# The output projection between two attentions, on integers and in two halves

### What does this kernel compute?

```python
def _dyn_quant(x):                      # one scale for each token
    s = jnp.maximum(jnp.max(jnp.abs(x), axis=-1, keepdims=True) / 127.0, EPS)
    q = jnp.clip(jnp.round(x / s), -127.0, 127.0)
    return (q, s)

def _w8a8_linear(x, w, b):
    qx, sx = _dyn_quant(x)
    qw, sw = _quant_weight(w)
    y = jnp.einsum('bnc,oc->bno', qx, qw) * (sx * sw[:, 0])
    return y + b

o = attn @ v                            # cross attention, 16 heads
x = x + _w8a8_linear(o, wo, bo)
# the layer behind it
h0 = _layernorm(x)                      # residual of that layer
h = _rms(h0, ln_w)                      # what wq, wk, wv read
...
x = x + (h0 + attention @ wo + experts)
```

### What does the change do?

The projection between the attentions takes the rounded integers, and the tokens go in two halves:

- Integers: a token's rounded numbers (with the rounding constant still added) are transposed, and ACT's eviction subtracts the constant by its bias. There are no low halves and no dequantising pass; a tile takes four matmuls. The token's scale is applied where the projection is added to x (`wdq`).
- Halves: the first half's maximum, scaling and rounding stand in DVE's program between the last units of the last batch; the second half's come after it. PE turns and projects one half after the other, into banks of their own. Statistics, roots and normalisation go half by half.
- The bias is added to x by POOL in two instructions, in the last batch, behind the low half of the keys and before the cuts of the last four experts.
- The residual `xn` is made by POOL, behind its two roots and its clearing instructions; DVE waits for it where the second attention's output is first added.

```diff
@@ POOL
             for b in range(B):
                 cross_k_lo(b)
+                if b == B - 1:
+                    for c in range(2):
+                        ts = slice(c * TC, (c + 1) * TC)
+                        nc.gpsimd.tensor_tensor(x[:, ts, :], x[:, ts, :], bo[:, :].unsqueeze(1).broadcast_to([P, TC, D]),
+                                                ALU.add).then_inc(pool_added, 1)
                 for n in range(sum(CUT_WITH[:b]), sum(CUT_WITH[:b + 1])):
...
-            root_of_both()
-            root_layernorm(3)
+            for c in range(2):
+                root_of_both(c)
...
             for t in range(TB):
                 nc.gpsimd.memset(kb2[t][:, :, 1, :], 0.0).then_inc(kb_zeroed, 1)
+            residual()
@@ residual, on POOL
+                pool.wait_ge(rstd_ready, 5)
+                link(nc.gpsimd.tensor_scalar(shifted[:, :], meanvar[:, :, 1], LN_EPS, 0.0, ALU.add, ALU.add))
+                link(nc.gpsimd.tensor_tensor(rstd[:, :], shifted[:, :], half_neg[:, :], ALU.pow))
+                for t in range(T):
+                    nc.gpsimd.tensor_scalar(xn[:, t, :], x[:, t, :], meanvar[:, t, 0:1], rstd[:, t:t + 1],
+                                            ALU.subtract, ALU.mult).then_inc(residual_made, 1)
@@ ACT
-            split_hi(2, None)
+            for c in range(CHUNKS):
+                for k in range(KB):
+                    act.wait_ge(blocks_transposed, 8 + c * KB + k + 1)
+                    nc.scalar.activation(xt_hi[:, k, c * CHUNK:(c + 1) * CHUNK], ps[:, 4 * c + k, :], ACT.Identity,
+                                         bias=neg_round[:, 0:1], scale=1.0).then_inc(xt_hi_ready, 1)
@@ DVE, new functions
+            def o_maximum(c):
+                vec.wait_ge(x_normed, (c + 1) * TC + 1)
+                link(nc.vector.tensor_reduce(amax[:, ts], work[:, ts, :], AX.X, ALU.max, apply_absolute_value=True))
+            def o_scale(c):
+                link(nc.vector.tensor_scalar(dq[:, ts], amax[:, ts], 1.0 / 127, Q8_EPS, ALU.mult, ALU.max))
+                nc.vector.tensor_scalar(wdq[:, ts], dq[:, ts], 1.0 / WS, None, ALU.mult)
+                link(nc.vector.reciprocal(recip[:, ts], dq[:, ts]))
+            def o_scaled(first, end):
+                for t in range(first, end):
+                    last = nc.vector.tensor_scalar(work[:, t, :], work[:, t, :], recip[:, t:t + 1], 127.0,
+                                                   ALU.mult, ALU.min)
+                link(last)
+            def o_rounded(c):
+                for t in range(c * TC, (c + 1) * TC):
+                    last = nc.vector.tensor_scalar(work[:, t, :], work[:, t, :], -127.0, INT_ROUND, ALU.max, ALU.add)
+                last.then_inc(src_ready, 1)
+            def add_projected(c):
+                vec.wait_ge(pool_added, T + c + 1)
+                for t in range(c * TC, (c + 1) * TC):
+                    vec.wait_ge(xo_out, t // 2 * 2 + 2)
+                    nc.vector.scalar_tensor_tensor(x[:, t, :], ps[:, 4 * c + 2 + t % TC // 2, (t % 2) * D:(t % 2) * D + D],
+                                                   wdq[:, t:t + 1], x[:, t, :], ALU.mult, ALU.add).then_inc(xo_added, 1)
...
+            def both_norms(c):
+                vec.wait_ge(rstd_ready, 4 + c)
...
@@ DVE, last batch of the cross attention
                     nc.vector.tensor_copy(xpt[:, u % 2, 0, :], ps[:, 4, :]).then_inc(x_pt, 1)
+                    if not more and u == XU - 3:
+                        o_maximum(0)
+                    if not more and u == XU - 2:
+                        o_scale(0)
+                        o_scaled(0, 2)
+                if not more:
+                    o_scaled(2, TC)
+                    o_rounded(0)
@@ DVE, behind it
-            q8(work, work, T, amax, recip, dq, src_ready)
-            link(nc.vector.tensor_tensor(x[:, :, :], x[:, :, :], bo[:, :].unsqueeze(1).broadcast_to([P, T, D]), ALU.add))
-            split_lo(2, None)
...
+            o_maximum(1)
+            o_scale(1)
+            o_scaled(TC, T)
+            o_rounded(1)
+            add_projected(0)
+            add_projected(1)
+            both_norms(0)
+            both_norms(1)
             split_lo(3, ln_w)
...
-            for t in range(T):
-                last = nc.vector.tensor_scalar(xn[:, t, :], x[:, t, :], meanvar[:, t, 0:1], rstd[:, t:t + 1],
-                                               ALU.subtract, ALU.mult)
-            link(last)
@@ DVE, second attention's output
             def add_attention(b):
+                vec.wait_ge(residual_made, T)
@@ PE
-            transpose_tokens(2, work)
...
+            def turn_rounded(c):
+                if c == 0:
+                    pe.wait_ge(x_masked, B * XU)
+                else:
+                    pe.wait_ge(x_normed, T + 1)
+                pe.wait_ge(src_ready, 4 + c + 1)
...
+            for c in range(CHUNKS):
+                turn_rounded(c)
+                project_o(c)
+            transpose_tokens(3, work)
```

More of the change, by code:

```diff
@@ L429, in build @@
         kb_zeroed = sem("kb_zeroed")
+        residual_made = sem("residual_made")
         v_ready = sem("v_ready")
@@ L727, in _ @@
                 pool.wait_ge(fp8_scaled, t + 1)
-                nc.gpsimd.tensor_tensor(x[:, t, :], x[:, t, :], work[:, t, :], ALU.add).then_inc(fp8_added, 1)
+                nc.gpsimd.tensor_tensor(x[:, t, :], x[:, t, :], work[:, t, :], ALU.add).then_inc(pool_added, 1)
             root_layernorm(1)
@@ new lines, in add_projected @@
+            def add_projected(c):
[4 more added lines that the diff above has]
+                                                   wdq[:, t:t + 1], x[:, t, :], ALU.mult, ALU.add).then_inc(xo_added, 1)
+                    if t % TC:
+                        vec.wait_ge(xo_added, t)
+                        stat(t - 1, x)
+                vec.wait_ge(xo_added, (c + 1) * TC)
+                stat((c + 1) * TC - 1, x)
+                vec.wait_ge(stat_made, 3 * T + (c + 1) * TC)
+                for t in range(c * TC, (c + 1) * TC):
+                    last = nc.vector.bn_aggr(meanvar[:, t, :], stats[:, t, :])
+                last.then_inc(stats_ready, 1)
@@ L1291, in _ @@
+            def both_norms(c):
+                vec.wait_ge(rstd_ready, 4 + c)
+                for t in range(c * TC, (c + 1) * TC):
+                    last = nc.vector.tensor_scalar(work[:, t, :], x[:, t, :], meanvar[:, t, 0:1], rstd2[:, t:t + 1],
+                                                   ALU.subtract, ALU.mult)
+                last.then_inc(src_ready, 1)
             layernorm(1, src_ready, lambda: ternary(0))
@@ L1931, in _, with project_o @@
             cross_attend(B - 1, False)
-            transpose_tokens(2, work)
-            pe.wait_ge(xt_ready, 12)
-            for t in range(T):
-                rows = slice(t * P, (t + 1) * P)
-                if t >= 4:
-                    pe.wait_ge(xo_added, t - 3)
-                products(ps[:, 4 + t % 4, 0:D],
-                         [((xt_hi[:, k, rows], xt_lo[:, k, rows]), (xwo_hi[:, k, :], xwo_lo[:, k, :]))
-                          for k in range(KB)]).then_inc(xo_out, 1)
-            pe.wait_ge(xo_added, T)
-            transpose_tokens(3, work)
-            pe.wait_ge(xt_ready, 16)
+            def turn_rounded(c):
[4 more added lines that the diff above has]
+                pe.wait_ge(src_ready, 4 + c + 1)
+                for k in range(KB):
+                    for t in range(TC):
+                        last = nc.tensor.transpose(ps[:, 4 * c + k, t * P:(t + 1) * P],
+                                                   work[:, c * TC + t, k * P:(k + 1) * P], ident[:, :])
+                    last.then_inc(blocks_transposed, 1)
+            def project_o(c):
+                pe.wait_ge(xt_hi_ready, 8 + (c + 1) * KB)
+                for t in range(c * TC, (c + 1) * TC):
+                    rows = slice(t * P, (t + 1) * P)
+                    n = 0
+                    for k in range(KB):
+                        for w in (xwo_hi, xwo_lo):
+                            last = mm(ps[:, 4 * c + 2 + t % TC // 2, (t % 2) * D:(t % 2) * D + D], xt_hi[:, k, rows],
+                                      w[:, k, :], start=(n == 0), stop=(n == 3))
+                            n += 1
+                    last.then_inc(xo_out, 1)
+            for c in range(CHUNKS):
+                turn_rounded(c)
+                project_o(c)
+            transpose_tokens(3, work)
+            pe.wait_ge(xt_ready, 12)
             pe.wait_ge(fw_ready, FW)
```

52 lines of the change are left out of this document (19 added, 33 removed).

### What did one profiled run look like?

One profiled execution on the slowest core, in us unless ns is written; L12 is line 12 of the kernel. 1 busy time (PEld: TensorE's weight loads), 2 busy tenths in 40 slices (PEclk: granted clock), 3 DMA queues, 4 the chain that ended last, 5 costly groups with the idle time before them and its releaser, 6 DMA issues.

```text
span 827.0 us, 16334 instructions
## 1 busy us (share of the span) xinstructions
PE 622.4 (75%) x5400; PEld 423.1 (51%) x5400; DVE 570.0 (69%) x1932; ACT 436.9 (53%) x1213; POOL 461.6 (56%) x422
## 2 busy tenths in 40 slices
PE   0367997578888557789999998997768877777760
PEld 0133665356656444466666766766643444444540
DVE  5999558788888779677786886785558433444445
ACT  4833442177877513575766676666621455555540
POOL 1041753188897713686986995774321565655630
PEclk9758998779999968899999999999997899999995
DMA  9400131224744600240423223224036222222327
GB/s 296 177 1 1 52 102 47 81 77 154 229 152 128 217 1 0 52 78 14 91 55 87 40 50 55 52 40 166 1 139 260 63 90 73 87 81 82 88 61 254
DMA packets 83467, 78.05 MB, mean 94 GB/s; under 512 B 49408, under 2 KB 75776, under 8 KB 82880
## 3 DMA queue, kind: packets, MB, share of 16 engines
q1 hardware_dynamic: 78880, 64.39, 26.8%
q0 software_dynamic: 4512, 12.71, 5.2%
HBM read 47.53 MB, written 18.55 MB: 80 GB/s over the span
## 4 chain that ended last, share of the span: by engine, by line
PE 33%; DVE 27%; ACT 12%; issue 11%; POOL 9%; another core or an unknown queue 3%; DMA 2%; SPq 1%; DVEq 0%; ACTq 0%; POOLq 0%
PE ps L1826 5%; ACT arena L1063 5%; PE ps L2118 5%; PE ps L2024 4%; PE ps L2040 3%; DVE arena L1514 3%; PE ps L2141 2%; PE ps L1883 2%; PE ps L2007 2%; ACT arena L979 2%; POOL arena L837 2%; POOL arena L831 1%; PE ps L2130 1%; PE ps L1750 1%
## 5 line engine op out<-in xcount | busy, mean ns | idle before, releaser
L1063 ACT ACTIVATE arena<-arena,tiny 128x128 f32<-128x128 f32 (+1 forms) x256 | 113.2, 443 | 45.8 <-DVE tiny L1514 45.7
L837 POOL TENSOR_TENSOR arena<-arena,tiny 128x512 f32<-128x512 f32 x64 | 93.8, 1466 | 56.5 <-DVE tiny L1526 56.4
L1522 DVE COPY arena<-ps 128x512 f32<-128x512 f32 x64 | 44.2, 690 | 57.1 <-PE ps L2007 56.8
L2024 PE MATMUL ps<-arena 128*64 128x128 f32 x768 | 56.1, 279 | 27.1 <-ACT arena L1049 15.2
L1514 DVE CUSTOM_DVE_ANT_0 arena<-ps,causal 128x128 f32<-128x128 f32 (+1 forms) x256 | 75.9, 352 | 0.5 <-issue 0.5
L878 POOL DMA_INDIRECT y_store<-arena x47 | 46.4, 988 | 53.4 <-DVE arena L1685 47.3
L2118 PE MATMUL ps<-arena 128*128 (+1 forms) x282 | 68.6, 379 | 7.6 <-issue 7.5
L1826 PE MATMUL ps<-arena,xt_hi 128*128 128x512 f16 (+1 forms) x224 | 64.2, 372 | 7.9 <-DVE xt_lo L1286 3.7
L2024 PEld LDWEIGHTS ps<-arena 128*64 128x64 f32 x768 | 41.8, 136 | 49.5 <-issue 36.0
L872 POOL DMA_INDIRECT arena<-h_store,arena x47 | 46.0, 980 | 33.9 <-DVE arena L1645 19.9
L1659 DVE SCALAR_TENSOR_TENSOR ps<-ps,arena 128x256 f32<-128x256 f32 x47 | 20.3, 432 | 61.8 <-ACT arena L1115 44.6
(11 more groups left out here) (295 smaller groups left out, 1709.7 us busy)
## 6 DMA issues: line engine op xcount, KB each, us to landing
e_store<-arena SPq DMA_DIRECT2D x13, 768.0 KB, 4.3
arena<-e_store SPq DMA_DIRECT2D x13, 768.0 KB, 9.8
work<-w_dram SPq DMA_DIRECT2D x27, 256.0 KB, 4.6
xn<-w_dram SPq DMA_DIRECT2D x21, 256.0 KB, 4.7
arena<-w_gate_up_t_dram SPq DMA_DIRECT2D x2, 1024.0 KB, 9.0
arena<-wq_dram SPq DMA_DIRECT2D x2, 1024.0 KB, 8.2
arena<-wo_dram SPq DMA_DIRECT2D x2, 1024.0 KB, 5.6
work<-y_store SPq DMA_DIRECT2D x8, 256.0 KB, 5.6
```

Source lines behind the costliest of these rows:

```text
L837: nc.gpsimd.tensor_tensor(p, p, arec[:, u % 4, :].unsqueeze(2).broadcast_to([P, GH, L]), ALU.mult)\
L1063: nc.scalar.activation(p, p, ACT.Exp, bias=anm[:, u % 4, h:h + 1], scale=-1.0, accum_out=asum[:, u % 4, h:h + 1]).then_inc(a_exp, 1)
L2024: last = mm(ps[half * HD:(half + 1) * HD, 5, pair * P:(pair + 1) * P], av[b % 2][:, k, g * HD:(g + 1) * HD], apt[:, u % 2, k, h * P:(h + 1 ...
```

### What were the times without the change?

| what | value |
| --- | --- |
| median of 3 runs | 793.95 us (793.32 to 794.41) |
| span of the profiled execution | 827.0 us |
| busy, PE | 622.4 us (75%) |
| busy, DVE | 570.0 us (69%) |
| busy, POOL | 461.6 us (56%) |
| busy, ACT | 436.9 us (53%) |
| mean granted TensorE clock | 0.919 |

### Did it help?

Change in run time: -0.57%.

The changed kernel takes 789.38 us (median of 20 runs, 786.16 to 795.08) against 793.71 before (20 runs, 791.26 to 798.4). The ratio is 0.9943, with a 95% interval of 0.9927 to 0.9958: 4.3 us less, where 4.5 were forecast. The profiled execution spans 784.8 us.

What follows compares the result with a forecast made beforehand. Bound by the unbroken chain between the attentions, 284.45 to 318.02 us, mostly DVE. A at 297.0 plus 16.45 gives the first rotation at 313.45, a gain of 4.5: 789.4 us, range 780.0 to 792.5.

Steps and rivals of the forecast that it cites:

- the hold: Last batch: DVE's first-half scalings and roundings wait out POOL's instructions beside them, 0.6 to 3.3 us each, not 0.35.
- The rival without a hold: Passes slip between POOL's instructions and stay in DVE's holes: gain 13.4, 780.5 us; chance 0.15.
- A: Time at which the second half of the tokens is rounded: 297.0 likeliest, 294.2 to 297.5, 288.2 with every engine free.
- the branch given second place: Last POOL subtraction falls behind the first half's roundings, which end near 288.5; second half's scales held until about 292; A 294.2.
- The bias additions: Two POOL instructions before the last four experts' cuts: 3.75 us together (2.8 to 4.2), shifting those cuts later.
- From A to the first rotation: Second half rounded to first rotation: statistics 7.45, root 1.5, normalisations 1.35, clearing 0.85, then 3.75 and projection 1.55; sum 16.45.
- The slow end of the statistics: With PE at 1.2 GHz, last pair at A + 6.35 and second half's statistics ready at A + 8.5.
- The clock rival: PE works more thinly before the second attention's first eight projections; all eight at 1.2 GHz, about 797 us; chance 0.06.
- The clearing: POOL's two clearing instructions behind the root hold DVE's second-half normalisation: two holds cost 0.85 us.
- POOL's root beside DVE: POOL's power holds none of the first half's normalising passes, so nothing added; by the skill's rule, gain 3.5.
- The residual is hidden: POOL's power of 1.85 and eight passes of about 0.4, 5 to 7.5 us behind the clearing, cost nothing.
- Its own signs of being wrong: Passes at 0.35, bias additions over 2.5, POOL's residual before the first token split, or projections at 0.43 us each.

Runs made afterwards that it cites:

- no_hold: Changed kernel with in-place multiplications and subtraction of expert cuts 10 to 12 replaced by a clearing, low halves left out: 784.69 us, ratio 0.9881.
- act_round: Changed kernel with ScalarE scaling and rounding each tile in one pass, DVE keeping maximum and scales: 785.75 us, ratio 0.9902.
- bias_gap: Changed kernel with the bias additions moved in front of POOL's wait for the last batch's scores: 787.46 us, ratio 0.9909.
- after_again: The changed kernel, unchanged, profiled a second time: 795.94 us in its one timed run, span 794.1.
- best: Changed kernel with ScalarE scaling and rounding, bias additions before the scores wait, residual on DVE, clearing ahead of the roots: 783.22 us, ratio 0.9839.
- busy: Changed kernel plus ten matmuls that nothing reads on PE, in front of the last transposes: 791.45 us, ratio 0.9958.

### Why was the prediction right, and where it was not?

The total was right (4.3 against 4.5), and so was the mechanism that decides it: the hold. The sum reached it with terms that were off on both sides. The span forecast for the profiled execution (822.5) was not: it spans 784.8, since the 33 us too many were that one execution's. Times of after are moved by the difference of the sixth copies (1.93 in the first profile of after, 0.68 the other way in the second) to stand beside the prediction's.

- **The hold: right.** Passes of 3.20, 0.75, 0.78, 0.58 and 0.70 us stood where 0.35 was the price without it (0.35 and 0.29 in the second half), and no_hold and act_round gave 3.5 and 3.0 us back. The rival without a hold is refuted.
- **A: mis-sized.** 297.0 was taken, with 294.2 for the case that the last subtraction falls behind the first half's roundings. The first profile is that case: A = 291.98 + 1.93 = 293.9. The second is the case that was taken, with one rounding held, and still A = 295.65 - 0.68 = 295.0: the forecast put two roundings behind the subtraction and one was there, and the cuts ended at 290.40 - 0.68 = 289.7, not 291.5 (in the first profile they did end at 289.56 + 1.93 = 291.5). So the branch given second place is one of the two that occur, and the other was priced 2 us too high.
- **The bias additions: mis-sized.** 2.44 us each (4.88 for two) where 1.9 were taken and 2.1 was called the bound from above. bias_gap shows that their place isn't what M hangs on.
- **From A to the first rotation: right as a sum.** 16.45 forecast; 308.51 - 291.98 = 16.5 and 312.55 - 295.65 = 16.9 measured. The statistics took 6.7 in the first profile and 8.4 in the second (forecast between 6.4 and 8.5, by the clock), and the first projection 2.9 and 1.6 (forecast 1.55). Behind A, the low clock lay on the last transposes and the first projection in the one, and on the first half's integer projection, the second half's integer transposes and part of the last transposes in the other, and the sum hardly saw it. The slow end of the statistics, A + 8.5, had a slip: its terms for the last pair (8 x 0.23, 0.2, 0.66 and 16 x 0.21) add up to 6.06, not 6.35. In the first profile, the windows around the projection and behind it, and PE's transposes ahead of them, read (the windows: us, busy by engine PE, PEld, DVE, ACT, POOL, granted clock, DMA share, GB/s):

```profile
305.50:308.60 3.10, 2.98 (x8) 1.05 (x9) 0.16 (x2) 0.00 (x0) 3.10 (x4) 0.50 0.00 0
309.00:325.00 16.00, 10.64 (x68) 5.55 (x67) 13.13 (x25) 6.28 (x8) 9.42 (x8) 0.93 0.00 1
```

```profile
300.00 4.06 PE L1803 MATMUL ps<-ident,work 128*128 128x128 f32 x16 [3.94 <-DVE work L1358]
```

  A granted clock of 0.50 is the lower level, 1.2 GHz. It was 1.00 from 295 to 298 and 0.50 from 300 to 308; PE had stood idle for 3.94 us in front of the transposes. The clock rival, which needed seven slow projections of eight, is refuted: the clock was back within the first two.
- **The clearing: right.** The first two normalisations of the second half took 586 and 687 ns and the other two 396 and 400; 1.83 for four where 1.35 is the price, so 0.48 of the 0.85 forecast.
- **POOL's root beside DVE: right.** It held none of the first half's four normalisations (379 to 406 ns each, beside the power of 1.05 us at 299.11). The rule of the Trainium skill (SBUF — State Buffer, "Who interferes with whom"), that the port pair is held for the whole GpSimd instruction, fits the subtractions of this kernel (3.20 us for a scaling under one of 3.10); for this power the trace doesn't bear it out.
- **The residual is hidden: wrong.** This is the step of the sum that failed. Eight passes at 1.28 (10.21 in all), where 0.4 was taken and 0.69 called the bound from above; they end at 313.88, in front of the first token split, and the chain goes through them. The third rotation is 1.7 us later for it. What is left of the 7.6 us that the first rotation gained is 5.9 at the third, and 6.7 at M; in the second profile 6.15 becomes 3.1, and 4.85 at M.
- **Its own signs of being wrong.** One came true in full, POOL's residual in front of the first token split. Two came true in part: the first of the two bias additions took 2.55 (over 2.5), the second 2.38, and in the first profile the first projection and part of the second, not the other six, ran at about 0.43 us a matmul. None of them undoes the hold.

So A was forecast 2 to 3 us too late, and POOL's residual takes back only 0.9 to 1.3 of that between the first rotation and M: the gain at M is 6.7 in one profile and 4.85 in the other, not 4.5. That the total still comes out at 4.3 was luck in that part: stages behind M, which the forecast took as unchanged, differ too. The second attention takes 260.0 and 260.9 us from its first copy to its last in the two profiles of before, 260.9 and 263.8 in those of after, and between these ends in all the others. 1.7 of after_again's lie between its second copy and its fifth (16.1 us at a granted clock of 0.89, against 14.4 at 1.00 in the first profile); best and busy have the same. The rest lies at the end. From the 49th copy to the last it takes 59.46 us in the first profile of before and 60.37 in its second, 60.38 and 61.58 in those of after, and the difference sits in units 63 and 64, whose windows read for before, after, after_again and best, in this order (columns as above):

```profile
599.00:607.00 8.00, 4.58 (x48) 3.71 (x48) 5.07 (x7) 2.31 (x9) 1.89 (x1) 1.00 0.01 2
```

```profile
591.00:599.30 8.30, 6.00 (x48) 4.54 (x48) 4.78 (x6) 1.70 (x7) 1.89 (x1) 0.79 0.01 2
```

```profile
598.40:606.70 8.30, 6.95 (x48) 5.27 (x44) 3.81 (x4) 0.88 (x3) 1.07 (x1) 0.59 0.01 2
```

```profile
589.00:597.10 8.10, 6.72 (x44) 5.03 (x40) 3.61 (x4) 0.90 (x3) 0.84 (x1) 0.58 0.01 2
```

About the same matmuls at a granted clock of 1.00, 0.79, 0.59 and 0.58. Before's own second profile has 0.79 there, so it isn't the change alone; whether the change makes the low clock more frequent stays open. The median (789.38) is 2.8 us longer than the profiled run of after (786.63), and the runs without a profile don't show why. The two profiles show where such a difference can lie: after_again spans 9.3 us more than after, 2.6 ahead of the sixth copy, 1.9 in M, 2.9 in the second attention and 1.9 behind it.

### What carries over to other kernels?

Work moved into an engine's idle time is free only if no neighbour holds it there: look up what GpSimd does in VectorE's hole, and prefer an engine that isn't held (here ScalarE, 588 ns a pass beside the same cuts) for what is put there. An engine with 20 us of idle time is no cover until the moved instruction has been priced on that engine with operands of the same kind; a row of another form didn't bound it here (0.69 us for 512 columns, against 1.22 for 256). And where two queues run against each other without a fixed order, one profile shows one of several patterns: take a second one before explaining 2 us.

### What did the runs show of the hardware that was not expected?

- GpSimd's subtract-and-multiply with two per-partition operands took 1.22 us for 256 columns (median of eight; 1.77 the longest), and its multiplication by one per-partition operand and a constant 0.69 for 512. Whether the second operand is the cause wasn't tried.
- What is held doesn't go by the size of DVE's instruction: a scale operation on four columns took 1.66 us under a subtraction and 0.17 in the open, while the reduction over 1024 columns took 1.21 to 1.22 in both cases.
- GpSimd's clearing holds DVE passes as its arithmetic does (128x1536 in no_hold, 128x512 in after).
- DVE holds GpSimd as well: the residual pass of 1.77 us started at 312.11, just behind DVE's addition of two SBUF tensors (L1560, 312.09, 0.69 us), and in the second profile the one of 1.77 us had such an addition beside it too (313.94).
